# Residual and bias seeded into PSUM ahead of the up projection, LayerNorm by bn_stats, its passes dealt out anew

## The chip, the cores and the metric

One core of a Trainium2 chip runs the whole program. The metric is the device time of one execution in microseconds (us); before the change the median of 3 runs is 151.52 us (150.98 to 151.83).

## The reference, cut to what matters

```python
# x: (64, 64, 512) fp32; stream: (64,) in {1, 2}; E = 3 experts, H = 512, BN = 256
Wd, bd, Wu, bu = W_down[stream], b_down[stream], W_up[stream], b_up[stream]
h = einsum('bsh,bhk->bsk', x, Wd) + bd[:, None, :]
h = gelu(h, approximate=False)
h = einsum('bsk,bkh->bsh', h, Wu) + bu[:, None, :]
h = x + h
mean = mean(h, axis=-1); var = mean(square(h - mean), axis=-1)
h = (h - mean) * rsqrt(var + 1e-5)
out = h * ln_w[stream][:, None, :] + ln_b[stream][:, None, :]
```

Each of the 64 batches (64 rows of 512) chooses the weights of one expert.

## The kernel before, in words

**Tiling.** The batches are sorted by expert at the start, and two batches of one expert make a tile of 128 rows; room for an odd count gives 33 tiles. Every tile passes through the same stages. Each matmul product is made of three float32r products (high x high, high x low, low x high), so each operand is kept as a rounded high half and a low rest.

**Stages of tile t.** SyncE loads `x_sb` (8 buffers). TensorE transposes it into PSUM (`transpose_x`, four 128x128), ScalarE copies the high half (`x_hi`), VectorE makes the low half (`x_lo`), TensorE multiplies (`down`, 12 matmuls of 256 columns into `h_ps`), VectorE adds `b_down` (`down_bias`), ScalarE applies Gelu (`gelu`), TensorE transposes (`transpose_g`, two), ScalarE and VectorE split again (`g_hi`, `g_lo`), TensorE multiplies (`up`, 6 matmuls of 512 columns into `y_ps`, two banks). GpSimd has meanwhile made `xb` = x + `b_up` (`add_bias`, four tiles ahead).

**LayerNorm of tile t.** VectorE: `residual` (L560) adds `y_ps` and `xb` into `r` and sums it; `minus_mean` (L567). ScalarE: `square` (L407) with an accumulated sum, `centre` (L415). VectorE: `variance` (L573). GpSimd: `power` (L334, to the -0.5) and `scale` (L343, by `ln_w`). VectorE: `shift` (L597) multiplies by `rstd` and adds `ln_b` into `res`. SyncE and ScalarE each store half of `res`.

**What sets the order.** Every engine runs a list written out by hand: a `body(t, c)` per tile, some unrolled at either end, the rest in a hardware loop over eight tiles. Engines meet by semaphores alone, and each engine takes its list strictly in order. In `body(t)` TensorE issues `transpose_g(t)`, `down(t+1)`, `transpose_x(t+3)`, `up(t)`. VectorE: `residual(t-1)`, `variance(t-2)`, `g_lo(t)`, `minus_mean(t-1)`, `down_bias(t+1)`, `x_lo(t+2)`, `shift(t-3)`. ScalarE: `g_hi(t-1)`, a store, `square(t-2)`, `gelu(t)`, `x_hi(t+2)`, `centre(t-2)`. GpSimd: `scale(t)`, `power(t)`, `add_bias(t+4)`.

**The start.** The bias and LayerNorm vectors are broadcast to 128 rows by DMA, in SyncE's queue between the loads of x: `b_down` (L267), then `b_up` (L270), `ln_w` (L273), `ln_b` (L276). `add_bias` begins with `pool.wait_ge(bu_in, 16)`. TensorE runs 11 matmuls on the identity after the sort's matmul (L663) and 3 after the first transposes (L722). **The end** is written out for the last three tiles: the last two are scaled on VectorE (`scale_last`).

Of the kernel before, what the change touches and what calls it, by code (L numbers as in the profile page):

```python
# [25 lines left out]
def adapter_program(nc, x, itok, w_down, b_down, w_up, b_up, ln_w, ln_b, out):  # L26
# [27 lines left out]
    WARM_UPS_BEFORE, WARM_UPS_AFTER = 11, 3  # L54

    with ExitStack() as ctx:
# [242 lines left out]
        def _(pool):  # L299
# [37 lines left out]
            def scale(t, c):  # L337

                e = expert_of(pool, t)
                pool.wait_ge(centred_ready, t + 1)  # L340
                if from_tile(t, DEEP):
                    pool.wait_ge(res_ready, t - DEEP + 1)
                pool.tensor_tensor(scaled[:, c % DEEP, :], centred[:, c % PAR, :], lnw_rows[:, ds(e * H, H)],  # L343
                                   ALU.mult).then_inc(scaled_ready, 1)
# [428 lines left out]
```

## Time and profile before

| | |
|---|---|
| Median of 3 runs | 151.52 us (150.98 to 151.83) |
| Span of the profiled execution | 150.9 us |
| TensorE (PE) busy, matmul | 127.5 us, 84% |
| VectorE (DVE) busy | 124.2 us, 82% |
| GpSimd (POOL) busy | 108.7 us, 72% |
| ScalarE (ACT) busy | 89.5 us, 59% |
| Mean granted TensorE clock | 0.962 of full speed |
| DMA | 23.10 MB, 153 GB/s on average |

The profile gives for its execution the span from the first to the last instruction; the median of the unprofiled runs is 0.6 us above it, and no other time of that execution is given. Busy matmul time is modelled at its ends, so a busy PE is not PE at its peak; starts are what tells the pace. Idle time of an engine names what it waited for last. In the rows "a<-b" is what is written from what.

### The profile page before, as it was taken

What the parts mean: (1) busy time and instruction counts of PE and PEld (TensorE: products, weight loads), DVE (VectorE), ACT (ScalarE), POOL (GpSimd) and SP (SyncE); (2) the same over time, 40 slices, a digit from 0 to 9 for tenths busy, and PEclk for the clock granted to TensorE, in tenths of its full rate; (3) what the DMA queues carried; (4) which work ended last, traced back from release to release, by engine and by line L of the source; (5) the groups of instructions that cost most, each with busy time, mean ns of one, the idle gap of its engine ahead of it and who ended that gap; (6) DMA issues with size and microseconds to landing.
All of it is one profiled execution on the core that took longest, in us unless ns stands there. A gap on an engine that the chain in (4) does not pass through costs nothing.

```text
span 150.9 us, 4104 instructions
## 1 busy us (share of the span) xinstructions
PE 127.5 (84%) x822; PEld 111.2 (74%) x823; DVE 124.2 (82%) x299; ACT 89.5 (59%) x205; POOL 108.7 (72%) x112
## 2 busy tenths in 40 slices
PE   0038564999999999999999999999999999999640
PEld 0037564999989998988988888888888888897310
DVE  0486343656699999998999999899999999999895
ACT  3261234257777676666666676777676767665531
POOL 3263080198888888988988888888888888889641
PEclk9999786599999999999999999999999999999998
DMA  4930899999755445444445555545554222221455
GB/s 127 309 125 15 250 277 300 270 246 262 206 173 172 141 139 143 139 141 141 139 139 149 155 154 151 154 147 153 156 160 119 70 70 70 74 72 35 104 139 141
DMA packets 13469, 23.10 MB, mean 153 GB/s; under 512 B 2320, under 2 KB 3856, under 8 KB 13456
## 3 DMA queue, kind: packets, MB, share of 16 engines
q1 hardware_dynamic: 9840, 17.72, 41.2%
q10 hardware_dynamic: 3616, 5.25, 12.6%
q8 instruction: 4, 0.07, 0.2%
q14 instruction: 9, 0.07, 0.2%
HBM read 14.57 MB, written 8.65 MB: 154 GB/s over the span
## 4 chain that ended last, share of the span: by engine, by line
DVE 48%; issue 17%; DVEq 12%; PE 10%; DMA 7%; SPq 3%; POOL 1%; ACT 0%; ACTq 0%
DVE res L597 19%; DVE r L560 13%; DVEq L184 8%; DVE hb L547 5%; PE h_ps L689 5%; DMA bd_rows<-in_L_cond_b_down_dram 4%; PE y_ps L715 3%; DMA itok_all_i<-in_itok_B_dram 3%; DVE gT_lo L553 3%; DVE xT_lo L540 2%; PE xT_ps L677 1%; SPq L255 1%; DVE even_count L504 1%; DVE var_eps L573 1%; DVEq L597 1%
## 5 line engine op out<-in xcount | busy, mean ns | idle before, releaser
L343 POOL TENSOR_TENSOR scaled<-centred,lnw_rows 128x512 f32<-128x512 f32 x31 | 40.8, 1316 | 14.9 <-ACT centred L415 8.2
L328 POOL TENSOR_TENSOR xb<-x_sb,bu_rows 128x512 f32<-128x512 f32 x33 | 42.6, 1297 | 7.1 <-DMA bu_rows<-in_L_cond_b_up_dram 7.1
L597 DVE SCALAR_TENSOR_TENSOR res<-scaled,rstd,lnb_rows 128x512 f32<-128x512 f32 x33 | 44.2, 1339 | 1.0 <-POOL rstd L334 0.5
L407 ACT ACTIVATE sq_junk<-r,r_nmean 128x512 f32<-128x512 f32 x33 | 23.9, 724 | 34.4 <-DVE r_nmean L567 34.4
L390 ACT CAST xT_hi<-xT_ps 128x512 fp32r<-128x512 f32 x33 | 18.7, 567 | 11.6 <-PE xT_ps L677 11.6
L540 DVE TENSOR_TENSOR xT_lo<-xT_ps,xT_hi 128x512 fp32r<-128x512 f32 x33 | 22.5, 682 | 3.3 <-ACT xT_hi L390 3.3
L689 PE MATMUL h_ps<-wd_hi,xT_hi 128*128 x132 | 24.9, 312 | 0.0
L715 PE MATMUL y_ps<-wu_hi,gT_hi 128*128 x66 | 23.9, 444 | 0.7 <-ACT gT_hi L400 0.7
L560 DVE SCALAR_TENSOR_TENSOR r<-y_ps,xb 128x512 f32<-128x512 f32 x33 | 22.4, 679 | 2.4 <-PE y_ps L715 1.4
L415 ACT ACTIVATE centred<-r,r_nmean 128x512 f32<-128x512 f32 x31 | 22.4, 723 | 1.4 <-DVE r_nmean L567 1.4
L677 PE MATMUL xT_ps<-ident,x_sb 128*128 128x128 f32 x132 | 20.7, 281 | 2.5 <-DMA x_sb<-in_x_dram 2.5
L334 POOL TENSOR_TENSOR rstd<-var_eps,half_neg 128x1 f32<-128x1 f32 x33 | 18.6, 565 | 4.0 <-DVE var_eps L573 4.0
L689 PE MATMUL h_ps<-wd_lo,xT_hi 128*128 x132 | 21.5, 286 | 0.0
L689 PE MATMUL h_ps<-wd_hi,xT_lo 128*128 x132 | 21.4, 285 | 0.0
L547 DVE TENSOR_TENSOR hb<-h_ps,bd_rows 128x256 f32<-128x256 f32 x33 | 14.0, 425 | 9.0 <-DMA bd_rows<-in_L_cond_b_down_dram 3.3
L715 PE MATMUL y_ps<-wu_hi,gT_lo 128*128 x66 | 20.8, 396 | 0.4 <-DVE gT_lo L553 0.4
L715 PE MATMUL y_ps<-wu_lo,gT_hi 128*128 x66 | 21.1, 401 | 0.0
L689 PEld LDWEIGHTS h_ps<-wd_hi,xT_hi 128*128 128x128 f32 x132 | 18.8, 198 | 0.0
L689 PEld LDWEIGHTS h_ps<-wd_lo,xT_hi 128*128 128x128 f32 x132 | 18.5, 194 | 0.0
L689 PEld LDWEIGHTS h_ps<-wd_hi,xT_lo 128*128 128x128 f32 x132 | 18.3, 193 | 0.0
L677 PEld LDWEIGHTS xT_ps<-ident,x_sb 128*128 128x128 f32 x132 | 15.9, 144 | 2.8 <-issue 2.7
L698 PE MATMUL gT_ps<-ident,g 128*128 128x128 f32 x66 | 13.9, 293 | 4.3 <-ACT g L395 4.3
(65 smaller groups left out, 141.6 us busy)
## 6 DMA issues: line engine op xcount, KB each, us to landing
x_sb<-in_x_dram SPq DMA_DIRECT2D x66, 128.0 KB, 3.0
out_dram<-res ACTq DMA_DIRECT2D x33, 128.0 KB, 2.3
out_dram<-res SPq DMA_DIRECT2D x33, 128.0 KB, 2.6
wu<-in_L_cond_W_up_dram SPq DMA_DIRECT2D x3, 512.0 KB, 7.1
wd<-in_L_cond_W_down_dram ACTq DMA_DIRECT2D x2, 512.0 KB, 5.7
bu_rows<-in_L_cond_b_up_dram SPq DMA_DIRECT2D x1, 768.0 KB, 8.8
lnw_rows<-in_L_cond_ln_w_dram SPq DMA_DIRECT2D x1, 768.0 KB, 9.5
lnb_rows<-in_L_cond_ln_b_dram SPq DMA_DIRECT2D x1, 768.0 KB, 10.7
```

Source lines behind the costliest of these rows:

```text
L328: pool.tensor_tensor(xb[:, c % DEEP, :], x_sb[:, c % FAR, :], bu_rows[:, ds(e * H, H)], ALU.add).then_inc(xb_ready, 1)
L343: pool.tensor_tensor(scaled[:, c % DEEP, :], centred[:, c % PAR, :], lnw_rows[:, ds(e * H, H)], ALU.mult).then_inc(scaled_ready, 1)
L390: act.copy(xT_hi[:, c % PAR, :], xT_ps[c % PAR][:]).then_inc(xhi_ready, 1)
L407: act.activation(sq_junk[:], r[:, c % DEEP, :], ACT.Square, bias=r_nmean[:, c % DEEP:c % DEEP + 1], accum_out=sq_sum[:, c % DEEP:c % DEEP ...
L415: act.activation(centred[:, c % PAR, :], r[:, c % DEEP, :], ACT.Identity, bias=r_nmean[:, c % DEEP:c % DEEP + 1]).then_inc(centred_ready, 1)
L540: dve.tensor_tensor(xT_lo[:, c % PAR, :], xT_ps[c % PAR][:], xT_hi[:, c % PAR, :].bitcast(F32), ALU.subtract).then_inc(xlo_ready, 1)
L547: dve.tensor_tensor(hb[:, c % PAR, :], h_ps[c % PAR][:, 0:BN], bd_rows[:, ds(e * BN, BN)], ALU.add).then_inc(hb_ready, 1)
L560: dve.scalar_tensor_tensor(out=r[:, c % DEEP, :], in0=y_ps[c % PAR][:], scalar=1.0, in1=xb[:, c % DEEP, :], op0=ALU.mult, op1=ALU.add, acc ...
L597: dve.scalar_tensor_tensor(out=res[:, c % FAR, :], in0=scaled[:, c % DEEP, :], scalar=rstd[:, c % DEEP:c % DEEP + 1], in1=lnb_rows[:, ds(e ...
L677: mm = pe.transpose(xT_ps[c % PAR][:, chunk], x_sb[:, c % FAR, chunk], ident[:])
L689: mm = pe.matmul(h, x_half[:, c % PAR, k * P:(k + 1) * P], w_half[:, ds(w0 + k * BN, BN)], start=(w_half is wd_hi and x_half is xT_hi and ...
L715: mm = pe.matmul(y_ps[c % PAR][:], g_half[:, c % PAR, k * P:(k + 1) * P], w_half[:, ds(w0 + k * H, H)], start=(n == 0 and k == 0), stop=(n ...
```

## The change

- TensorE no longer starts `y_ps` afresh. `y_ps` has four banks; at the start 16 matmuls on the identity (in place of the 11 warm-up ones) write every element of the four banks. For each tile ScalarE copies `xb` into the bank (`seed`), and `up` adds onto it, all six matmuls with `start=False`, after a wait for `seeded`.
- `h_ps` and `gT_ps` now share a bank (`hg_ps`), columns 0 to 255 and 256 to 511.
- `residual`, `minus_mean` and ScalarE's `square` and `centre` are gone. VectorE runs `bn_stats` on the PSUM bank, `bn_aggr` for mean and variance, adds eps, and makes `scaled` = (y - mean) x `ln_w` straight from PSUM. ScalarE multiplies by `rstd` (`rescale`), GpSimd adds `ln_b` (`shift`). For the last two tiles VectorE does both in one instruction (`shift_last`).
- GpSimd's `shift` runs one tile late (`shift(t-1)`, `power(t)`, `add_bias(t+4)`), and ahead of its loop it waits for `ln_b`, where it waited for `ln_w`.
- VectorE reads four expert numbers with one load per tile in place of two loads.
- The lags of the stores grow (14 to 16, 5 to 6).

```diff
-            warm_up(WARM_UPS_BEFORE)
+            for bank in y_ps:
+                for k in range(H // P):
+                    mm = pe.matmul(bank[:, k * P:(k + 1) * P], ident[:], ident[:], start=(k == 0), stop=(k == H // P - 1),
+                                   skip_group_check=True)
+                mm.then_inc(banks_set, 1)
...
             def up(t, c, e):
 
                 w0 = e * (KB * H)
-                if from_tile(t, PAR):
-                    pe.wait_ge(r_ready, t - PAR + 1)
                 pe.wait_ge(ghi_ready, t + 1)
                 if isinstance(t, int) and t == 0:
                     pe.wait_ge(w_hi_ready, 2 * E)
+                pe.wait_ge(seeded, t + 1)
...
-                        mm = pe.matmul(y_ps[c % PAR][:], g_half[:, c % PAR, k * P:(k + 1) * P],
-                                       w_half[:, ds(w0 + k * H, H)], start=(n == 0 and k == 0),
-                                       stop=(n == 2 and k == KB - 1))
+                        mm = pe.matmul(y_ps[c % YBANKS][:], g_half[:, c % PAR, k * P:(k + 1) * P],
+                                       w_half[:, ds(w0 + k * H, H)], start=False,
+                                       stop=(n == 2 and k == KB - 1), skip_group_check=True)
```

ScalarE:

```diff
-            def square(t, c):
...
-            def centre(t, c):
...
+            def seed(t, c):
+
+                act.wait_ge(xb_ready, t + 1)
+                if from_tile(t, YBANKS):
+                    act.wait_ge(scaled_ready, t - YBANKS + 1)
+                else:
+                    act.wait_ge(banks_set, YBANKS)
+                act.copy(y_ps[c % YBANKS][:], xb[:, c % DEEP, :]).then_inc(seeded, 1)
+
+            def rescale(t, c):
+
+                act.wait_ge(scaled_ready, t + 1)
+                act.wait_ge(rstd_ready, t + 1)
                 if from_tile(t, PAR):
-                    act.wait_ge(scaled_ready, t - PAR + 1)
+                    act.wait_ge(res_ready, t - PAR + 1)
+                act.activation(normed[:, c % PAR, :], scaled[:, c % DEEP, :], ACT.Copy,
+                               scale=rstd[:, c % DEEP:c % DEEP + 1]).then_inc(normed_ready, 1)
...
             gelu(0, 0)
             wu_high(2)
+            seed(0, 0)
             g_hi(0, 0)
             x_hi(2, 2)
 
             def body(t, c):
+
+                seed(t, c)
 
                 if from_tile(t, 2):
                     g_hi(t - 1, c - 1)
                 if from_tile(t, STORE_B_LAG):
                     store(t - STORE_B_LAG, c - STORE_B_LAG)
-                if from_tile(t, 2):
-                    square(t - 2, c - 2)
                 gelu(t, c)
                 x_hi(t + 2, c + 2)
-                if from_tile(t, 2):
-                    centre(t - 2, c - 2)
+                if from_tile(t, 3):
+                    rescale(t - 3, c - 3)
...
             last = TILES - 1
             g_hi(last - 2, last - 2)
-            square(last - 3, last - 3)
+            seed(last - 1, last - 1)
             gelu(last - 1, last - 1)
-            centre(last - 3, last - 3)
+            rescale(last - 4, last - 4)
+            store(last - 7, last - 7)
             g_hi(last - 1, last - 1)
+            seed(last, last)
+            gelu(last, last)
+            rescale(last - 3, last - 3)
             store(last - 6, last - 6)
-            centre(last - 2, last - 2)
-            square(last - 2, last - 2)
-            gelu(last, last)
+            g_hi(last, last)
+            rescale(last - 2, last - 2)
             store(last - 5, last - 5)
-            g_hi(last, last)
```

GpSimd:

```diff
-            pool.wait_ge(lnw_in, 16)
+            pool.wait_ge(lnb_in, 16)
 
             def body(t, c):
-                scale(t, c)
+                if exists(t - 1):
+                    shift(t - 1, c - 1)
                 power(t, c)
                 add_bias(t + DEEP, c + DEEP)
...
             for t in range(TILES - DEEP, TILES):
-                if t < TILES - 2:
-                    scale(t, t)
+                if t - 1 < LAST:
+                    shift(t - 1, t - 1)
                 power(t, t)
```

VectorE:

```diff
+            def stats(t, c):
+
+                dve.wait_ge(y_ready, t + 1)
+                dve.bn_stats(r_stats[:, c % DEEP, :], y_ps[c % YBANKS][:]).then_inc(stats_ready, 1)
...
+            def scale(t, c, e=None):
...
+                dve.wait_ge(mv_ready, t + 1)
+                if from_tile(t, DEEP):
+                    dve.wait_ge(normed_ready, t - DEEP + 1)
+                dve.scalar_tensor_tensor(out=scaled[:, c % DEEP, :], in0=y_ps[c % YBANKS][:],
+                                         scalar=r_mv[:, c % DEEP, 0:1], in1=lnw_rows[:, ds(e * H, H)],
+                                         op0=ALU.subtract, op1=ALU.mult).then_inc(scaled_ready, 1)
...
             def body(t, c):
 
+                near = experts_near(t) if from_tile(t, 2) and exists(t + 1) else [None] * 4
                 if exists(t - 1):
-                    residual(t - 1, c - 1)
-                if exists(t - 2):
-                    variance(t - 2, c - 2)
+                    stats(t - 1, c - 1)
                 if exists(t):
                     g_lo(t, c)
                 if exists(t - 1):
-                    minus_mean(t - 1, c - 1)
+                    dve.wait_ge(stats_ready, t)
                 if exists(t + 1):
-                    down_bias(t + 1, c + 1)
+                    down_bias(t + 1, c + 1, near[3])
+                if exists(t - 1):
+                    mean_var(t - 1, c - 1)
+                if exists(t - 1):
+                    variance(t - 1, c - 1)
                 if exists(t + 2):
                     x_lo(t + 2, c + 2)
-                if exists(t - 3):
-                    shift(t - 3, c - 3)
+                if exists(t - 1):
+                    scale(t - 1, c - 1, near[1])
...
             last = TILES - 1
...
+            stats(last - 1, last - 1)
             g_lo(last, last)
...
+            dve.wait_ge(stats_ready, last)
+            mean_var(last - 1, last - 1)
+            scale(last - 1, last - 1, e_last[1])
             variance(last - 1, last - 1)
...
+            stats(last, last)
+            dve.wait_ge(stats_ready, last + 1)
+            mean_var(last, last)
+            shift_last(last - 1, e_last[1])
             variance(last, last)
...
+            scale(last, last, e_last[0])
+            shift_last(last, e_last[0])
```

## Rows read from the trace of the kernel before

**Rows 1.** The page: TensorE's busy time, and the chain that ended last, by engine.

```profile
PE 127.5 (84%) x822; PEld 111.2 (74%) x823; DVE 124.2 (82%) x299; ACT 89.5 (59%) x205; POOL 108.7 (72%) x112
DVE 48%; issue 17%; DVEq 12%; PE 10%; DMA 7%; SPq 3%; POOL 1%; ACT 0%; ACTq 0%
```

**Rows 2.** Timeline of TensorE: start us, us, engine line op, tiles, count.

```profile
31.17 0.38 PE L698 MATMUL gT_ps<-ident,g 128*128 128x128 f32 x2
...
34.64 0.38 PE L698 MATMUL gT_ps<-ident,g 128*128 128x128 f32 x2
...
36.28 0.60 PE L677 MATMUL xT_ps<-ident,x_sb 128*128 128x128 f32 x4
36.64 0.71 PE L715 MATMUL y_ps<-wu_hi,gT_hi 128*128 x2
...
55.48 0.38 PE L698 MATMUL gT_ps<-ident,g 128*128 128x128 f32 x2
...
134.32 0.38 PE L698 MATMUL gT_ps<-ident,g 128*128 128x128 f32 x2
...
141.90 0.44 PE L698 MATMUL gT_ps<-ident,g 128*128 128x128 f32 x2 [0.81 <-ACT g L395]
```

**Rows 3.** Timeline of VectorE: the same instruction in mid-kernel and near the end.

```profile
87.67 1.40 DVE L597 SCALAR_TENSOR_TENSOR res<-scaled,rstd,lnb_rows 128x512 f32<-128x512 f32 x1
...
145.14 0.74 DVE L597 SCALAR_TENSOR_TENSOR res<-scaled,rstd,lnb_rows 128x512 f32<-128x512 f32 x1
```

**Rows 4.** Groups of instructions, 40 to 140 us: busy us, mean ns, idle before, releaser.

```profile
L343 POOL TENSOR_TENSOR scaled<-centred,lnw_rows 128x512 f32<-128x512 f32 x29 | 38.2, 1318 | 14.1 <-ACT centred L415 7.4 <-DVE res L597 6.6
L328 POOL TENSOR_TENSOR xb<-x_sb,bu_rows 128x512 f32<-128x512 f32 x28 | 36.3, 1296 | 0.0
...
L540 DVE TENSOR_TENSOR xT_lo<-xT_ps,xT_hi 128x512 fp32r<-128x512 f32 x28 | 19.1, 681 | 0.0
L560 DVE SCALAR_TENSOR_TENSOR r<-y_ps,xb 128x512 f32<-128x512 f32 x28 | 19.0, 678 | 0.0
...
L334 POOL TENSOR_TENSOR rstd<-var_eps,half_neg 128x1 f32<-128x1 f32 x28 | 15.5, 552 | 0.0
...
L547 DVE TENSOR_TENSOR hb<-h_ps,bd_rows 128x256 f32<-128x256 f32 x28 | 11.9, 425 | 4.2 <-issue 1.1 <-PE h_ps L689 0.6
...
L553 DVE TENSOR_TENSOR gT_lo<-gT_ps,gT_hi 128x256 fp32r<-128x256 f32 x28 | 11.4, 408 | 0.0
L395 ACT ACTIVATE g<-hb 128x256 f32<-128x256 f32 x28 | 11.3, 403 | 0.4 <-DVE hb L547 0.4
...
L400 ACT CAST gT_hi<-gT_ps 128x256 fp32r<-128x256 f32 x28 | 10.0, 358 | 0.0
```

**Rows 5.** Timeline of ScalarE: two 512-column instructions back to back.

```profile
84.04 0.56 ACT L390 CAST xT_hi<-xT_ps 128x512 fp32r<-128x512 f32 x1
...
84.50 0.72 ACT L415 ACTIVATE centred<-r,r_nmean 128x512 f32<-128x512 f32 x1
```

**Rows 6.** Timeline of the start, three engines.

```profile
25.89 0.37 ACT L400 CAST gT_hi<-gT_ps 128x256 fp32r<-128x256 f32 x1
...
28.40 1.20 PE L715 MATMUL y_ps<-wu_hi,gT_hi 128*128 x2
...
29.75 5.04 POOL L328 TENSOR_TENSOR xb<-x_sb,bu_rows 128x512 f32<-128x512 f32 x4 [7.09 <-DMA bu_rows<-in_L_cond_b_up_dram]
```

**Rows 7.** The page's DMA issues: queue, count, KB each, us to landing.

```profile
lnb_rows<-in_L_cond_ln_b_dram SPq DMA_DIRECT2D x1, 768.0 KB, 10.7
```

**Rows 8.** Timeline of TensorE: its two restarts after a pause.

```profile
16.88 1.08 PE L677 MATMUL xT_ps<-ident,x_sb 128*128 128x128 f32 x4 [2.52 <-DMA x_sb<-in_x_dram]
...
24.65 0.69 PE L698 MATMUL gT_ps<-ident,g 128*128 128x128 f32 x2 [3.14 <-ACT g L395]
```

**Rows 9.** Windows of 0.1 us: length, PE busy (count), granted clock, DMA share, GB/s.

```profile
20.00:20.10 0.10, 0.10 (x3) 0.86 0.41 82
...
30.20:30.30 0.10, 0.10 (x2) 0.67 0.58 164
```

**Rows 10.** Timeline of VectorE: the last instruction of the program.

```profile
148.71 0.75 DVE L597 SCALAR_TENSOR_TENSOR res<-scaled,rstd,lnb_rows 128x512 f32<-128x512 f32 x1
```

More of the change, by code:

```diff
@@ L38, in adapter_program @@
     TO_EVEN = 1.5 * 2 ** 24
+    LAST = TILES - 2
     FAR = 8
@@ L335, in power, with shift @@
                                    ALU.pow).then_inc(rstd_ready, 1)
-            def scale(t, c):
+            def shift(t, c):
                 e = expert_of(pool, t)
[L340 to L344, printed above, removed]
+                pool.wait_ge(normed_ready, t + 1)
+                if from_tile(t, FAR):
+                    pool.wait_ge(stored[c % FAR], landed_count(t - FAR, c))
+                pool.tensor_tensor(res[:, c % FAR, :], normed[:, c % PAR, :], lnb_rows[:, ds(e * H, H)],
+                                   ALU.add).then_inc(res_ready, 1)
             pool.wait_ge(bu_in, 16)
@@ L382, in store @@
                     batch = place(t)
-                act.wait_ge(res_ready, t + 1)
+                if isinstance(t, int) and t >= LAST:
+                    act.wait_ge(last_ready, t - LAST + 1)
+                else:
+                    act.wait_ge(res_ready, t + 1)
                 act.dma_start(out[ds(batch, 1), :, :].rearrange("a s h -> (a s) h"), res[S:P, c % FAR, :],
@@ L532, in _, with experts_near @@
             e_last = [expert_of(dve, TILES - 1 - i) for i in range(EARLY)]
+            near_regs = [dve.alloc_register(f"near{i}") for i in range(4)]
+            def experts_near(t):
+                dve.reg_load(near_regs, tile_expert[0:1, ds(t - 2, 4)])
+                return [dve.snap(reg, min_val=0, max_val=E - 1) for reg in near_regs]
             dve.wait_ge(w_hi_ready, E)
@@ L588, in shift, with mean_var @@
+            def mean_var(t, c):
+                dve.bn_aggr(r_mv[:, c % DEEP, :], r_stats[:, c % DEEP, :]).then_inc(mv_ready, 1)
+            def variance(t, c):
+                dve.wait_ge(mv_ready, t + 1)
+                dve.tensor_scalar(var_eps[:, c % DEEP:c % DEEP + 1], r_mv[:, c % DEEP, 1:2], LN_EPS, None,
+                                  ALU.add).then_inc(var_ready, 1)
+            def scale(t, c, e=None):
                 if e is None:
                     e = expert_of(dve, t)
-                if isinstance(t, int) and t >= TILES - 2:
-                    dve.wait_ge(last_scaled, t - (TILES - 2) + 1)
-                else:
-                    dve.wait_ge(scaled_ready, t + 1)
@@ L594, in shift @@
[L594 to L599 removed]
+                if isinstance(t, int) and t == 0:
+                    dve.wait_ge(lnw_in, 16)
@@ new lines, in scale, with shift_last @@
+                dve.wait_ge(mv_ready, t + 1)
+                if from_tile(t, DEEP):
[3 more added lines that the diff above has]
+                                         op0=ALU.subtract, op1=ALU.mult).then_inc(scaled_ready, 1)
+            def shift_last(t, e):
+                dve.wait_ge(scaled_ready, t + 1)
+                dve.wait_ge(rstd_ready, t + 1)
+                dve.wait_ge(stored[t % FAR], landed_count(t - FAR, t))
+                dve.scalar_tensor_tensor(out=res[:, t % FAR, :], in0=scaled[:, t % DEEP, :],
+                                         scalar=rstd[:, t % DEEP:t % DEEP + 1], in1=lnb_rows[:, ds(e * H, H)],
+                                         op0=ALU.mult, op1=ALU.add).then_inc(last_ready, 1)
```

111 lines of the change are left out of this document (34 added, 77 removed).

## The prediction, made before the changed kernel ran

> **What bounds the kernel now.** I read the page first. TensorE and VectorE are both busy over four fifths of the span, and the chain that ended last runs mostly through VectorE, with TensorE at 10% [rows 1]. So VectorE looks like the bound. The next view, TensorE's timeline, says by how much. The two transposes `transpose_g(t)` open each body, so their starts are the clock of the kernel [rows 2]. From tile 1 (31.17) to tile 8 (55.48) there are 7 periods of 3.473 us, all alike (34.64 - 31.17 = 3.47); at their beginning the chain of waits holds TensorE's pieces alone, one behind the other. So 3.47 us is TensorE's floor. From tile 8 to tile 30 (134.32) 22 periods take 78.84 us, 3.584 each: there VectorE sets the pace, only 0.11 us above TensorE's floor. The last two periods (134.32 to 141.90) take 3.79 each, though their bodies have no `transpose_x`. This is the first thing to see: whatever is taken off VectorE, the middle can give back 0.11 us a tile and no more.
>
> Why VectorE is full shows in one instruction: `shift` takes 1.40 us beside GpSimd's work and 0.74 when GpSimd is quiet [rows 3]. It has two SBUF inputs; `residual` and `x_lo`, with one PSUM and one SBUF input, take 0.68 in every execution [rows 4].
>
> **The change part by part.**
>
> *VectorE.* Out go `residual` (0.68), `minus_mean`, one small accumulator read and `shift` (1.41 on average). In come `bn_stats`, `bn_aggr` and `scale`. `scale` reads PSUM and SBUF like L560: 0.68. `bn_stats` on 128x512 of PSUM is not in the trace. Bounds: 0.41 below (L553, half the columns), 1.40 above (the dearest pass); I take 0.68, the price of the two passes over 512 PSUM columns [rows 3, 4]. `bn_aggr` and the eps: small instructions, together 0.3. The sum is 0.68 + 0.41 (`g_lo`) + 0.43 (`down_bias`) + 0.3 + 0.68 (`x_lo`) + 0.68 = 3.18 us at most, since neighbours overlap a little, against 3.47 [rows 4]. VectorE stops being the bound; only a `bn_stats` above about 1.0 us would make it one again. No steady VectorE instruction has two SBUF inputs any more, so the blocking with GpSimd goes.
>
> *ScalarE.* The risk is its order: `seed(t+1)` now stands in front of `g_hi(t)`. The loop that must close once per tile is `gelu(t)` 0.40, `x_hi` 0.56, `rescale` 0.72, `seed` 0.56, `g_hi` 0.36, then on VectorE `g_lo` 0.41 and `down_bias` 0.43, then `gelu(t+1)`. `rescale` I price as `centre` (0.72, one per-row operand), `seed` as `x_hi` (0.56), both from 0.4 to 0.9 by the nearest rows [rows 4, 5]. A back-to-back ScalarE instruction starts 0.1 us before the last has ended (84.50 against 84.04 + 0.56) [rows 5]. Sum 3.44, less five overlaps of about 0.09, plus three handovers of about 0.05: 3.15 us. That is under 3.47, slack 0.3 us. The store's issue between `g_hi` and `gelu` is covered by the two VectorE passes; where that cover is gone it would cost up to 0.5.
>
> *GpSimd.* `shift` 1.32 (as L343), `power` 0.55, `add_bias` 1.30: 3.17 us, as before [rows 4]. Its queue is in order too: its input comes from the end of ScalarE's body and `xb` must be back before the next `seed`: 3.2 us out of 3.47. It holds, with 0.25 us to spare; behind a late `seed` stand `g_hi`, the store and `gelu`, and behind these TensorE.
>
> So in the middle TensorE is the bound: 29 periods from tile 1 to tile 30 at 3.473 = 100.7 us against 103.15 (31.17 to 134.32): gain 2.4 us. I take off 0.2 for the three jumps of the loops. The last two periods lack `transpose_x`, which costs 0.36 from start to start (36.28 to 36.64), 0.44 with the slower matmul behind it: 3.03 each, 6.06 against 7.58, gain 1.5 us [rows 2].
>
> *The start, where the change costs.* Before, `up(0)` needs only `g_hi(0)`, done at 26.26, and begins at 28.40. `xb(0)` is needed later, by `residual`. GpSimd cannot start on it before `b_up` has landed, 29.75, and four take 5.04 us, so `xb(0)` is there at 31.0 [rows 6]. After, `up(0)` waits for `seed(0)`, which waits for `xb(0)`, and `g_hi(0)` stands behind `seed(0)` on ScalarE. `seed` 31.1 to 31.65, `g_hi` to 32.0: `up(0)` starts at 32.05, 3.65 us later. Behind it TensorE, in order, holds `transpose_x(3)`, `transpose_g(1)` and everything else. Nothing hides this: TensorE is the bound from here to the end.
>
> The pause does more. At its restart at 16.88 TensorE ran at the lower of its two clock levels, 1.2 GHz, and 2.4 GHz came back at 20.0, 3.1 us after; after the restart at 24.65 it came back at 30.25, 5.6 us after [rows 8, 9]. Before, `up(0)` and what follows has only 28.40 to 30.25 = 1.85 us at the low level. After, TensorE stands still from 28.7 to 32.05, and it will then be low for 3.1 to 5.6 us. Each slow microsecond does half the work, so the extra loss is (3.1 - 1.85)/2 = 0.6 to (5.6 - 1.85)/2 = 1.9 us. I take 1.35. Start in all: 3.65 + 1.35 = 5.0 us (4.3 to 5.5). The Trainium skill (TensorE: Matmul & The Clock Gate, section Part 1: The HAM clock gate) says that the window which decides on the clock runs freely and does not begin with the kernel's work. The two unlike recoveries agree with it; by that rule alone no better value than the whole of 0.6 to 1.9 can be given.
>
> The 16 identity matmuls instead of 11 fit in front of the first x (landing at 16.88): 11 took 4.1 us from 10.25 in the timeline, 16 take 6.0. What they win in clock for `down(0)` is lost in the wait for `b_down`. The wait for `ln_b` (issued at 28.7, 10.7 us to landing [rows 7]) holds GpSimd until 40; `xb(4)` is then ready at 41.9, and `seed(4)` is wanted only at about 46.
>
> *The end.* Before, from `transpose_g(32)` at 141.90 to the end of the span is 9.0 us. `square` leaves the chain, but GpSimd's own chain takes its place. ScalarE has `gelu(32)`, `rescale(29)` (ends 0.35 after `transpose_g(32)`), then GpSimd `shift(29)` 1.3, `power(30)` 0.55, ScalarE `rescale(30)` 0.72, GpSimd `shift(30)` 1.3, `power(31)` 0.55, and `shift_last(31)` 0.75 waits for that, in front of `variance(32)` 0.15, `power(32)` beside `scale(32)` 0.7, `shift_last(32)` 0.75. With ten handovers of 0.05 that is 7.6; hops that overlap take off 0.3, and the last store needs the 1.45 us that it takes now (149.46 to 150.9) [rows 4, 10]: 8.75. Gain 0.25 us.
>
> **Sum** against the span of 150.9: + 5.0 (start) - 2.2 (middle) - 1.5 (last two periods) - 0.25 (end) = + 1.05, span 151.95. The median of the runs is 0.6 above the span; the time is 152.5 us.
>
> **The rivals.**
>
> 1. *No change.* Same mechanism, better luck in two terms: the clock comes back after 3.1 us (- 0.7), and the end's chain is not GpSimd's, since VectorE's wait for `power(31)` is met earlier (down to -1.0). Then + 5.0 - 0.7 - 2.2 - 1.5 - 1.0 = - 0.4 to + 0.5, 151.1 to 152.0 us. For it: both bounds are within the rows. Against it: the end's POOL prices are steady (1.30, 0.55).
>
> 2. *Faster, on the other side.* `b_up` or its first use comes earlier than I read, for example because GpSimd's `xb(0)` is not what `up(0)` meets last. The place is the wait of `up(0)` for `seeded`. Without it the 5.0 us at the start fall to about 0.5, and the rest stands: the span comes to 150.9 + 0.5 - 2.2 - 1.5 - 0.25 = 147.45, the time to 148.0. It decides if `xb(0)` is ready before 27.8. Against it: SyncE's queue is the same up to the load of tile 8, and the trace shows 7.09 us of waiting for this very DMA [rows 6]. A mixture (a pause of half the length, 1.8 us, and a clock that comes back early) gives 149.3 to 150.
>
> 3. *ScalarE or GpSimd as the bound.* If `seed` or `rescale` costs 0.2 more than I priced, or the store's issue is not covered, the loop closes in 3.55 to 3.65 us and the gain of the middle is gone: + 2.2 to + 5, so 154.7 to 157. For it: slack of only 0.25 to 0.3. Against it: every instruction in the loop has a near twin in the rows. The same time would come from a `bn_stats` of 1.3 us.
>
> **How the numbers follow.** Forecast 0.47, rival 1 0.22, rival 2 with its mixtures 0.13, rival 3 0.18. About 0.5% (0.75 us) is what a measurement of this kernel can tell from no change. The forecast's own range is 151.5 to 153.7: 0.3 of its 0.47 lies above 152.3, 0.17 within 0.5%. Slower = 0.30 + 0.18 = 0.48; same = 0.17 + 0.16 of rival 1 + 0.02 of rival 2 = 0.35; faster = 0.06 of rival 1 (a start that costs a little less than its lower bound as well) + 0.11 of rival 2 = 0.17. The range reaches over rival 1 and the low part of rival 3, and leaves out the rest: 150.0 to 155.0.
>
> **What would show it.** Right: TensorE idle for 3 to 3.5 us before L715 of tile 0 with `xb` or `gT_hi` as the releaser; a low clock until 35 to 37.7; starts of `transpose_g` 3.47 apart from tile 2 to 30; `bn_stats` and `scale` near 0.68; VectorE's busy time near 95 us, idle on TensorE's results. Wrong: periods over 3.5 with TensorE waiting for `g`, `gT_hi` or a seed; `up(0)` before 31; an end of under 8 us behind the last `transpose_g`.

## The result: 1.2% slower

The changed kernel takes 153.53 us (median of 4 runs, 153.02 to 153.84) against 151.65 us before: a ratio of 1.012, interval 1.008 to 1.016. Run again later beside other kernels it came out the same: 1.011 (1.004 to 1.019). The span of the profiled execution is 152.0 us, before 150.9. Ratios leave out executions more than 1.5% above the fastest of their kernel, while the medians beside them count all, so in experiments 1, 3 and 5 the two do not match exactly.

The page of the changed kernel, TensorE's and the others' busy time, then the chain that ended last by engine; they answer to [rows 1]:

```profile
PE 126.8 (83%) x832; PEld 114.0 (75%) x833; DVE 110.6 (73%) x266; ACT 83.5 (55%) x172; POOL 107.1 (70%) x112
PE 70%; DMA 9%; DVE 6%; SPq 4%; issue 3%; POOL 2%; ACT 1%; DVEq 1%; POOLq 1%; ACTq 0%
```

VectorE has lost 13.6 us of work, and the chain has moved from VectorE (48% before) to TensorE (70%). TensorE is the bound now, and still the kernel is slower. TensorE's timeline shows where (`transpose_g` is now L716, `up` L732), to be laid beside [rows 2]:

```profile
24.24 0.69 PE L716 MATMUL hg_ps<-ident,g 128*128 128x128 f32 x2 [3.64 <-ACT g L405]
...
31.91 1.21 PE L732 MATMUL y_ps<-wu_hi,gT_hi 128*128 x2 [3.57 <-ACT gT_hi L410]
...
39.30 0.38 PE L716 MATMUL hg_ps<-ident,g 128*128 128x128 f32 x2
...
136.49 0.38 PE L716 MATMUL hg_ps<-ident,g 128*128 128x128 f32 x2
...
139.52 0.38 PE L716 MATMUL hg_ps<-ident,g 128*128 128x128 f32 x2
...
142.56 0.39 PE L716 MATMUL hg_ps<-ident,g 128*128 128x128 f32 x2
```

| stretch | before, us | after, us | difference |
|---|---|---|---|
| to `transpose_g(0)` | 24.65 | 24.24 | -0.4 |
| `transpose_g(0)` to `transpose_g(2)` | 9.99 | 15.06 | +5.1 |
| `transpose_g(2)` to `(30)`, 28 periods | 99.68 (3.560 each) | 97.19 (3.471 each) | -2.5 |
| last two periods | 7.58 | 6.07 | -1.5 |
| behind the last `transpose_g` | 9.00 | 9.44 | +0.4 |
| span | 150.9 | 152.0 | +1.1 |

Each column is one execution. Measured from the start of the span, `transpose_g(2)` comes 4.7 us later than before (39.30 against 34.64).

The start in three engines, beside [rows 6]: GpSimd's `xb`, ScalarE's `seed(0)` (L419) and `g_hi(0)` (L410).

```profile
29.59 4.96 POOL L334 TENSOR_TENSOR xb<-x_sb,bu_rows 128x512 f32<-128x512 f32 x4 [7.21 <-DMA bu_rows<-in_L_cond_b_up_dram]
...
30.89 0.59 ACT L419 COPY y_ps<-xb 128x512 f32<-128x512 f32 x1 [5.20 <-POOL xb L334]
31.41 0.36 ACT L410 CAST gT_hi<-hg_ps 128x256 fp32r<-128x256 f32 x1
```

`b_up` lands, `xb(0)` is made, the bank is seeded, and only then come `g_hi(0)` and, at 31.91, `up(0)`, which ran at 28.40 before. The clock pays as well; windows of 1 us of TensorE (length, busy, granted clock, DMA share, GB/s), to be read against [rows 9]:

```profile
24.00:25.00 1.00, 0.76 (x4) 0.50 0.93 276
...
30.00:31.00 1.00, 0.00 (x0) 0.50 1.02 264
...
35.00:36.00 1.00, 1.00 (x7) 0.50 1.03 281
36.00:37.00 1.00, 1.00 (x9) 0.86 1.00 236
```

The clock was low before this pause: it fell during the wait of 3.64 us ahead of `transpose_g(0)`, as in the kernel before. There it came back at 30.25. Here TensorE stands still from 28.3 to 31.9, restarts at 1.2 GHz, and has 2.4 GHz again at about 36.3, 4.4 us after the restart.

Groups of instructions between 50 and 140 us (count, busy us, mean ns, idle before) answer to [rows 4]:

```profile
L349 POOL TENSOR_TENSOR res<-normed,lnb_rows 128x512 f32<-128x512 f32 x26 | 33.5, 1288 | 10.8 <-ACT normed L427 10.7
L600 DVE SCALAR_TENSOR_TENSOR scaled<-y_ps,r_mv,lnw_rows 128x512 f32<-128x512 f32 x27 | 20.0, 743 | 0.0
L427 ACT ACTIVATE normed<-scaled,rstd 128x512 f32<-128x512 f32 x27 | 19.5, 723 | 0.0
...
L579 DVE BATCH_NORM_STATS2 r_stats<-y_ps 128x6 f32<-128x512 f32 x26 | 18.1, 696 | 7.1 <-issue 6.9
...
L419 ACT COPY y_ps<-xb 128x512 f32<-128x512 f32 x26 | 15.3, 589 | 0.6 <-POOL xb L334 0.5
...
L405 ACT ACTIVATE g<-hb 128x256 f32<-128x256 f32 x26 | 10.9, 418 | 29.3 <-DVE hb L567 29.3
```

`bn_stats` costs 0.70 us, a pass like any other over 512 PSUM columns. ScalarE waits 29.3 us in all for `hb`, 1.1 us a tile; experiment 6 shows how much of that is room. Between 60 and 130 us TensorE is busy for 70.00 of 70.00 us, so in the middle nobody keeps it waiting.

### The profile page after: what moved, and what is told of

Same layout as the page of the kernel before. It is cut to its first block, busy times and chain, and to the rows that moved or that the text cites. A ratio compares the mean times of both kernels' runs of the same rounds, so it can differ in the third digit from the quotient of the medians.

```text
span 152.0 us, 4035 instructions
## 1 busy us (share of the span) xinstructions
PE 126.8 (83%) x832; PEld 114.0 (75%) x833; DVE 110.6 (73%) x266; ACT 83.5 (55%) x172; POOL 107.1 (70%) x112
## 4 chain that ended last, share of the span: by engine, by line
PE 70%; DMA 9%; DVE 6%; SPq 4%; issue 3%; POOL 2%; ACT 1%; DVEq 1%; POOLq 1%; ACTq 0%
PE y_ps L732 29%; PE hg_ps L707 28%; PE xT_ps L695 9%; DMA bu_rows<-in_L_cond_b_up_dram 6%; PE hg_ps L716 4%; DMA itok_all_i<-in_itok_B_dram 3%; SPq L258 2%; DVE own_only L504 2%; SPq L248 1%; POOL res L349 1%; ACT normed L427 1%; DVE tile_expert L533 1%; DVEq L550 1%; POOL rstd L340 1%; SPq L220 1%
## 5 line engine op out<-in xcount | busy, mean ns | idle before, releaser
L349 POOL TENSOR_TENSOR res<-normed,lnb_rows 128x512 f32<-128x512 f32 x31 | 39.9, 1288 | 15.5 <-ACT normed L427 15.3
L579 DVE BATCH_NORM_STATS2 r_stats<-y_ps 128x6 f32<-128x512 f32 x33 | 23.0, 696 | 9.3 <-issue 7.3
L732 PE MATMUL y_ps<-wu_hi,gT_hi 128*128 x66 | 23.9, 444 | 4.2 <-ACT gT_hi L410 4.2
L600 DVE SCALAR_TENSOR_TENSOR scaled<-y_ps,r_mv,lnw_rows 128x512 f32<-128x512 f32 x33 | 24.5, 743 | 0.2
L707 PE MATMUL hg_ps<-wd_hi,xT_hi 128*128 x132 | 24.5, 309 | 0.1
L427 ACT ACTIVATE normed<-scaled,rstd 128x512 f32<-128x512 f32 x31 | 22.4, 723 | 1.6 <-POOL rstd L340 1.6
L419 ACT COPY y_ps<-xb 128x512 f32<-128x512 f32 x33 | 19.5, 590 | 5.7 <-POOL xb L334 5.7
L340 POOL TENSOR_TENSOR rstd<-var_eps,half_neg 128x1 f32<-128x1 f32 x33 | 18.1, 549 | 6.2 <-DMA lnb_rows<-in_L_cond_ln_b_dram 5.1
L707 PE MATMUL hg_ps<-wd_hi,xT_lo 128*128 x132 | 21.2, 284 | 0.0
L707 PE MATMUL hg_ps<-wd_lo,xT_hi 128*128 x132 | 21.2, 284 | 0.0
L732 PE MATMUL y_ps<-wu_hi,gT_lo 128*128 x66 | 21.2, 403 | 0.0
L732 PE MATMUL y_ps<-wu_lo,gT_hi 128*128 x66 | 21.2, 402 | 0.0
L573 DVE TENSOR_TENSOR gT_lo<-hg_ps,gT_hi 128x256 fp32r<-128x256 f32 x33 | 13.6, 412 | 8.4 <-ACT gT_hi L410 8.3
L707 PEld LDWEIGHTS hg_ps<-wd_hi,xT_hi 128*128 128x128 f32 x132 | 18.6, 197 | 0.3 <-issue 0.3
L707 PEld LDWEIGHTS hg_ps<-wd_lo,xT_hi 128*128 128x128 f32 x132 | 18.2, 193 | 0.0
```

Of the source, the lines that this page charges most:

```text
L340: pool.tensor_tensor(rstd[:, c % DEEP:c % DEEP + 1], var_eps[:, c % DEEP:c % DEEP + 1], half_neg[:], ALU.pow).then_inc(rstd_ready, 1)
L349: pool.tensor_tensor(res[:, c % FAR, :], normed[:, c % PAR, :], lnb_rows[:, ds(e * H, H)], ALU.add).then_inc(res_ready, 1)
L419: act.copy(y_ps[c % YBANKS][:], xb[:, c % DEEP, :]).then_inc(seeded, 1)
L427: act.activation(normed[:, c % PAR, :], scaled[:, c % DEEP, :], ACT.Copy, scale=rstd[:, c % DEEP:c % DEEP + 1]).then_inc(normed_ready, 1)
L579: dve.bn_stats(r_stats[:, c % DEEP, :], y_ps[c % YBANKS][:]).then_inc(stats_ready, 1)
L600: dve.scalar_tensor_tensor(out=scaled[:, c % DEEP, :], in0=y_ps[c % YBANKS][:], scalar=r_mv[:, c % DEEP, 0:1], in1=lnw_rows[:, ds(e * H, H ...
```

## Experiments

All times are medians beside the kernel before on the same chip; the ratio is to that kernel.

### 1. Is it the wait for xb(0)?

```diff
 def seed(t, c):
+    first = isinstance(t, int) and t < DEEP
-    act.wait_ge(xb_ready, t + 1)
+    act.wait_ge(x_in[t], 32) if first else act.wait_ge(xb_ready, t + 1)
...
-    act.copy(y_ps[c % YBANKS][:], xb[:, c % DEEP, :])
+    act.copy(y_ps[c % YBANKS][:], x_sb[:, t, :] if first else xb[:, c % DEEP, :])
```

> The changed kernel with b_up left out for tiles 0 to 3: their banks are seeded straight from x_sb, so that the start doesn't wait for the b_up rows. Theory A (the new wait of up(0) for xb(0) and the low clock behind it cost the 5.1 us at the start, and everything else of the change gains): the start is back where it was before the change, transpose_g(2) at 34.6 to 35.2 instead of 39.3, no wait of 3.6 us ahead of the first up; the time falls by 4.3 to 5 us, to 148.5 to 149.3, under the kernel before by 2.2 to 3 us. Rival B (the four banks, the bank matmuls or some wait for ln_b cost the start just as much): transpose_g(2) stays above 37.5 and the time above 151.5.

The edit also adds waits that keep `x_sb` and `xb` from being overwritten too soon; they are not shown. Measured: 149.0, 150.3, 152.7 and 153.5 us, median 151.49, ratio 0.984 (0.976 to 0.993). The trace is of the execution of 152.7 us. `transpose_g(2)` starts at 34.28, as expected. But the gain is smaller than expected, and in the trace a second stall appears that the changed kernel doesn't have. Timeline of this kernel (`power` L343, `add_bias` L337, `seed` L426, `g_hi` L413, `down` L714, `up` L739):

```profile
39.38 0.56 POOL L343 TENSOR_TENSOR rstd<-var_eps,half_neg 128x1 f32<-128x1 f32 x1 [4.67 <-DMA lnb_rows<-in_L_cond_ln_b_dram]
...
39.92 1.26 POOL L337 TENSOR_TENSOR xb<-x_sb,bu_rows 128x512 f32<-128x512 f32 x1
...
41.21 0.59 ACT L426 COPY y_ps<-xb 128x512 f32<-128x512 f32 x1 [0.45 <-POOL xb L337]
41.73 0.37 ACT L413 CAST gT_hi<-hg_ps 128x256 fp32r<-128x256 f32 x1
...
42.24 0.73 PE L739 MATMUL y_ps<-wu_hi,gT_hi 128*128 x2 [2.25 <-ACT gT_hi L413]
...
44.36 1.20 PE L714 MATMUL hg_ps<-wd_hi,xT_hi 128*128 x4
```

GpSimd stood before `ln_b` until 39.4; `xb(4)` is behind it, `seed(4)` behind `xb(4)`, `g_hi(3)` behind `seed(4)` on ScalarE, `up(3)` behind that. The stall was followed by the low clock (granted 0.50 from 44 to 46), so that four matmuls of `down` took 1.20 us instead of 0.72. The two periods around it, 6.32 and 4.69 us, are 4.1 us longer than two of 3.47. How far the clock explains the spread of the four executions isn't shown, as only one was traced. In the changed kernel this second trap is covered by the first, as everything comes 5 us later.

### 2. With the second wait moved as well

```diff
-pool.wait_ge(lnb_in, 16)
 def body(t, c):
+    if isinstance(t, int) and t == 1:
+        pool.wait_ge(lnb_in, 16)
     if exists(t - 1):
         shift(t - 1, c - 1)
```

> As the first experiment (b_up left out for tiles 0 to 3), and GpSimd waits for ln_b only ahead of its first shift, behind xb(4). Theory A (two waits lie at the start, the second hidden behind the first: with the first gone, the wait for ln_b stood in front of xb(4) and so of seed(4) and g_hi(3), and took back 2.3 us): the stall of 2.25 us at up(3) goes or falls under 0.6 us, transpose_g(4) starts by about 41.8 where it was 44.1, and the time is 4.5 to 5.5 us under the changed kernel of this call. Rival (something else took it, ln_b's own first use only comes later): shift(0) then holds GpSimd just as long and the stall moves by one tile, gain under 3.5 us.

Measured: 148.24 us, ratio 0.979 (0.974 to 0.983), 5.2 us under the changed kernel measured with it (below); all four executions lie between 148.0 and 148.3. `transpose_g(4)` starts at 39.97. A rest of 0.55 us of stall has moved to `up(4)`: `shift(0)` is now the instruction that waits for `ln_b`. From `transpose_g(2)` to `(30)` it takes 97.84 us, against 101.08 in the trace of experiment 1; by the ratios, 0.979 against 0.984, the second repair is worth 0.8 us, within the two intervals. Part of the start is the clock and not the edit: in this execution the granted clock stayed at 1.00 through the whole start, and `transpose_g(2)` starts at 32.99, 1.3 us ahead of experiment 1. So the start's loss is the two loads, what is queued behind them, and the clock. The changed kernel measured with it:

> The changed kernel itself, for comparison on one chip with the others of this call: 1.0 to 1.3% above the kernel before, as it was; the time around the span 1.8 us, as in every run of which both are given.

It took 153.45 us, ratio 1.011 (1.004 to 1.019), its profiled span 151.8 us at a time of 153.67. The time around the span is 1.9 us in that execution and 1.8 us for the kernel before (151.51 at a span of 149.7).

### 3. How much of it is the clock?

```diff
+for _ in range(8):
+    pe.matmul(y_ps[3][:, 0:P], ident[:], ident[:], start=False, stop=True, skip_group_check=True)
 up(0, 0, e0)
```

> The changed kernel with 8 matmuls on the identity (added onto a bank that is seeded later) in the pause ahead of up(0). The wait itself stays. Theory A (of the 5.1 us about 1.1 to 1.4 are the clock, which came back at 36.3, 4.4 us after TensorE's restart): the clock is back by about 32, up(0) still starts at 31.9, and the time falls by 1.0 to 1.6 us, to 152.0 to 152.5. Rival (the clock's part is an artefact of the moment, all of it is the wait): within 0.4 us of 153.5.

Measured: 151.43 us, ratio 0.995 (0.988 to 1.001); the changed kernel has 1.012. That is a gain of some 2.6 us, more than the 1.0 to 1.6 expected. TensorE's timeline of this kernel, and its windows:

```profile
27.94 2.84 PE L748 MATMUL y_ps<-ident 128*128 128x128 f32 x16
31.22 0.73 PE L732 MATMUL y_ps<-wu_hi,gT_hi 128*128 x2 [0.43 <-ACT gT_hi L410]
...
36.63 0.38 PE L716 MATMUL hg_ps<-ident,g 128*128 128x128 f32 x2
```

```profile
29.00:30.00 1.00, 1.00 (x8) 0.60 0.92 277
...
31.00:32.00 1.00, 0.78 (x3) 1.00 1.12 262
```

The clock comes back before 30, during the added matmuls, and `up(0)` finds it high.

From `up(0)` to `transpose_g(2)` it takes 5.41 us at full clock, 7.39 in the changed kernel, and 6.24 in the kernel before, which ran its first 1.85 us low. The whole low stretch costs 2.0 us, of which the change adds 7.39 - 6.24 = 1.15. Work that computes nothing, put where TensorE would wait, buys back more than that. The other 0.7 us of the traced execution isn't the clock: `up(0)` starts at 31.22 instead of 31.91, since GpSimd could begin `xb(0)` at 28.88 instead of 29.59.

### 4. The loads moved into the idle time of the DMA engines, in both kernels

```diff
 load_w_up(sp, 0)
+sp.dma_start(bd_rows[:], rows_of(b_down, P)).then_inc(bd_in, 16)
+sp.dma_start(bu_rows[:], rows_of(b_up, P)).then_inc(bu_in, 16)
 sp.wait_ge(slots_ready, 2)
...
 load(1, 1, entries(1, 0, 2))
-sp.dma_start(bd_rows[:], rows_of(b_down, P)).then_inc(bd_in, 16)
...
 load(2, 2, entries(2, 0, 2))
-sp.dma_start(bu_rows[:], rows_of(b_up, P)).then_inc(bu_in, 16)
```

> The changed kernel with the loads of b_down and b_up issued right behind the first W_up, while the sort still runs and the DMA engines move 15 to 130 GB/s, instead of between the loads of x. Theory A: neither hb(0) (3.1 us for b_down) nor seed(0) (b_up) waits any more; up(0) can start near 25, when the last W_up is split, and the time falls by 6.5 to 8.5 us to 145 to 147. Rival (the DMA engines are the limit of the start whatever the order, so x, W_up or ln_w and ln_b come later by as much as b_up comes earlier): gain under 3 us, time over 150.5.

> The kernel before with the same early loads of b_down and b_up. It never waited for b_up ahead of up(0), so only hb(0) gains: 2.5 to 3.5 us, to 148 to 149. Theory A says that without the wait at the start the change as such is a gain: the changed kernel with early loads is then faster than this one by 2.5 to 3.5 us (2.5 us in the middle, 1.5 in the last two periods, less what the end loses). Rival (the change's middle is worth nothing on the clock): the two differ by less than 1 us.

Measured: the changed kernel with early loads 145.99 us, ratio 0.961 (0.956 to 0.966); the kernel before with early loads 149.07 us, ratio 0.980 (0.975 to 0.985). The difference between the two is 3.1 us, in the range that the theory gave. TensorE in the changed kernel with early loads:

```profile
21.63 0.44 PE L716 MATMUL hg_ps<-ident,g 128*128 128x128 f32 x2 [0.99 <-ACT g L405]
...
24.79 0.73 PE L732 MATMUL y_ps<-wu_hi,gT_hi 128*128 x2 [0.39 <-ACT gT_hi L410]
26.14 0.70 PE L732 MATMUL y_ps<-wu_lo,gT_hi 128*128 x2 [0.62 <-DVE wu_lo L231]
```

From `transpose_g(0)` on no pause is over 1 us, and the granted clock stays at 1.00; what is left are the low half of the last W_up and x. At the start the change still loses 0.85 us: `transpose_g(2)` starts at 31.07, in the kernel before with early loads at 30.22. The sign of the whole change thus depends on the place of the two bias loads: with them where they were, +1.2%; with them early in both kernels, 145.99 against 149.07, 2% faster.

### 5. The end

```diff
-LAST = TILES - 2
+LAST = TILES - 3
...
 g_hi(last, last)
-rescale(last - 2, last - 2)
...
+variance(last - 1, last - 1)
 scale(last - 1, last - 1, e_last[1])
-variance(last - 1, last - 1)
+shift_last(last - 2, e_last[2])
...
+variance(last, last)
 shift_last(last - 1, e_last[1])
-variance(last, last)
```

> The changed kernel with tile 30 too finished on VectorE (shift_last(30)), so that rescale(30) and shift(30) leave ScalarE and GpSimd, and variance before scale and shift_last. Theory A (behind the last transpose_g the end is GpSimd's chain: shift(29), power(30), rescale(30), shift(30), power(31), with VectorE waiting 1.7 us for rstd(31)): GpSimd runs power(30), power(31) back to back, the last VectorE instruction starts 1.0 to 1.3 us sooner after the last transpose_g than the 7.0 us of the changed kernel, and the time falls by 1.0 to 1.3 us. Rival (VectorE itself or the stores set the end, and the chain is only beside it): under 0.4 us.

The end of the changed kernel (`shift` L349, `power` L340, `rescale` L427, `shift_last` L609), beside [rows 10]:

```profile
145.11 0.72 ACT L427 ACTIVATE normed<-scaled,rstd 128x512 f32<-128x512 f32 x1 [1.64 <-POOL rstd L340]
...
146.01 1.26 POOL L349 TENSOR_TENSOR res<-normed,lnb_rows 128x512 f32<-128x512 f32 x1 [0.98 <-ACT normed L427]
...
147.23 0.55 POOL L340 TENSOR_TENSOR rstd<-var_eps,half_neg 128x1 f32<-128x1 f32 x1
147.95 0.75 DVE L609 SCALAR_TENSOR_TENSOR res<-scaled,rstd,lnb_rows 128x512 f32<-128x512 f32 x1 [1.73 <-POOL rstd L340]
...
149.57 0.75 DVE L609 SCALAR_TENSOR_TENSOR res<-scaled,rstd,lnb_rows 128x512 f32<-128x512 f32 x1
```

With the edit:

```profile
142.11 0.38 PE L716 MATMUL hg_ps<-ident,g 128*128 128x128 f32 x2
...
144.04 1.06 POOL L340 TENSOR_TENSOR rstd<-var_eps,half_neg 128x1 f32<-128x1 f32 x2
...
148.14 0.75 DVE L608 SCALAR_TENSOR_TENSOR res<-scaled,rstd,lnb_rows 128x512 f32<-128x512 f32 x1
```

The two `power` run back to back, and the last VectorE instruction starts 6.03 us behind the last `transpose_g` instead of 7.01: 0.98 us, just under the 1.0 to 1.3 expected. GpSimd's chain did set the end. The ratio, 0.995 (0.990 to 1.000) where the changed kernel has 1.012, points the same way. But the 12 executions of this kernel spread from 149.4 to 153.1 us, and their median of 152.07 us is 0.3% above the kernel before. So the size is read from the trace, and the gain in time is not shown by this experiment alone.

### 6. How much room has ScalarE's loop?

```diff
 seed(t, c)
+if from_tile(t, 2):
+    act.wait_ge(junk_done, t - 1)
+act.copy(act_junk[:], xb[:, c % DEEP, :]).then_inc(junk_done, 1)
```

> The changed kernel with one more 512-column copy on ScalarE in each body of tiles 1 to 30, behind seed and ahead of g_hi (about 0.6 us). Theory A, as predicted (the loop gelu, x_hi, rescale, seed, g_hi, g_lo, down_bias closes in 3.15 us against TensorE's 3.47, so its slack is 0.3 us): the period of transpose_g rises to 3.70 to 3.85 us and the time by 6 to 11 us. Rival (ScalarE idles 1.1 us a tile ahead of gelu, and that whole idle time is slack): the period stays under 3.52 and the time rises by less than 1.5 us.

GpSimd also waits for the added copy before it overwrites `xb` (not shown). Measured: 157.47 us, ratio 1.040 (1.034 to 1.046). Timeline of this kernel (`transpose_g` L723, `seed` L423, the added copy L459):

```profile
81.17 0.38 PE L723 MATMUL hg_ps<-ident,g 128*128 128x128 f32 x2
...
81.78 0.59 ACT L423 COPY y_ps<-xb 128x512 f32<-128x512 f32 x1
...
82.30 0.62 ACT L459 COPY act_junk<-xb 128x512 f32<-128x512 f32 x1
...
82.82 0.37 ACT L414 CAST gT_hi<-hg_ps 128x256 fp32r<-128x256 f32 x1
...
84.01 0.42 ACT L409 ACTIVATE g<-hb 128x256 f32<-128x256 f32 x1 [0.82 <-DVE hb L574]
...
84.83 0.38 PE L723 MATMUL hg_ps<-ident,g 128*128 128x128 f32 x2
```

The mean of 28 periods is 3.64 us, below the 3.70 to 3.85 expected: most are 3.61 to 3.66, a few 3.5, a few 3.8 to 4.0. The copy adds 0.52 from start to start (82.30 to 82.82), so the loop without it is 3.64 - 0.52 = 3.12 us: the predicted 3.15. Between 80.37 and 84.01 ScalarE and VectorE run this loop without a gap, so it is the bound here. The time rose by some 4 us over the changed kernel (1.040 against 1.012) and not by 6 or more, as I had priced the copy at its whole length. The idle time of 0.8 us ahead of `gelu` stays while the loop is the bound: it is the time of `g_lo` and `down_bias`, and no slack. Idle time inside a loop doesn't tell the room; the sum around it does.

### 7. How much room has VectorE?

```diff
 dve.wait_ge(y_ready, t + 1)
+dve.bn_stats(r_stats2[:], y_ps[c % YBANKS][:])
 dve.bn_stats(r_stats[:, c % DEEP, :], y_ps[c % YBANKS][:]).then_inc(stats_ready, 1)
```

> The changed kernel with bn_stats run twice on every tile (0.70 us more of VectorE, start to start 0.62). The prediction said that a bn_stats above about 1.0 us would make VectorE the bound again, by a sum of whole durations; from start to start the trace gives 2.83 us of VectorE work a tile, which with the extra makes 3.45, still just under 3.47. By the start-to-start sum: period 3.47 to 3.55, time up by 0.3 to 2.5 us (the end alone holds one more pass). By the prediction's sum of durations (3.28 + 0.70 = 3.98 less little): period 3.7 or more, time up by 6 us or more.

Measured: 160.82 us, ratio 1.062 (1.056 to 1.068); 28 periods from `transpose_g(2)` (38.60) to `(30)` (141.80) of 3.686. The start-to-start sum of 3.45 was too low by 0.24. The time rose by over 7 us, which is what the sum of durations asked for (6 us or more); but that sum, 3.98, is 0.3 above the measured period, so neither sum is right. The chain of waits names something that is no pass at all: the sequencer's load of the expert numbers. In the changed kernel, VectorE ahead of `bn_stats`, and that load (ns min/median/max):

```profile
84.26 0.74 DVE L600 SCALAR_TENSOR_TENSOR scaled<-y_ps,r_mv,lnw_rows 128x512 f32<-128x512 f32 x1
85.49 0.70 DVE L579 BATCH_NORM_STATS2 r_stats<-y_ps 128x6 f32<-128x512 f32 x1 [0.49 <-issue]
```

```profile
L550 DVEq TENSOR_LOAD <-tile_expert x30: 350/1198/1304, 38.9 to 139.3; - x30
```

In the changed kernel the wait of 0.49 us is covered by the period of 3.47. Next, the load in its old form.

```diff
-near = experts_near(t) if from_tile(t, 2) and exists(t + 1) else [None] * 4
+near = [None] * 4
```

> As the experiment with bn_stats twice, but the expert numbers are read as in the kernel before, by two loads of one number each (0.31 us) instead of one load of four (median 1.2 us) at the head of the body. Theory A (the load of four holds bn_stats back: with bn_stats twice VectorE's 3.45 us start to start and up to 0.5 us of that load make the 3.69 us measured): the period falls to 3.45 to 3.57 us and the time to 154 to 157.5. Rival (the load is beside the work, VectorE's passes themselves make 3.69): within 1.5 us of 160.8.

This went the other way: 165.88 us, ratio 1.095 (1.090 to 1.100), period 3.81. So the theory that the load of four is the dear form falls. Two loads of 0.31 us each stand in the queue behind the waits of the instructions ahead, where no pass covers them: `down_bias` starts late by 0.35 us, and the chain of waits holds the other ahead of `scale`. In that kernel:

```profile
86.38 0.42 DVE L568 TENSOR_TENSOR hb<-hg_ps,bd_rows 128x256 f32<-128x256 f32 x1 [0.35 <-issue]
```

What stands is that VectorE's tile takes 0.24 us more than its passes with one load and 0.36 with two, and that the chain of waits puts register loads in these gaps. No run is without them, so their price is read and not shown by an experiment. What sets the load of four to 0.35 or 1.2 us is open.

### 8. Why was VectorE the bound before?

```diff
-dve.scalar_tensor_tensor(out=res, in0=scaled, scalar=rstd, in1=lnb_rows, op0=ALU.mult, op1=ALU.add)
+dve.tensor_scalar(res, scaled, rstd, None, ALU.mult, ALU.add, accum_out=one_sum)
```

> The kernel before, with ln_b left out of shift except in the last two tiles: a multiply by rstd with an accumulated sum, one SBUF input in place of two. Theory A (VectorE set the pace of the middle by 0.11 us a tile because the two-input pass stood still beside GpSimd): the pass takes 0.7 us or less beside GpSimd in place of 1.40, the periods of transpose_g fall from 3.58 to 3.47 to 3.50, and the time falls by 2 to 3 us. Rival (GpSimd or the order of ScalarE set the pace): the pass gets shorter and the period stays above 3.54.

Measured: 147.42 us, ratio 0.977 (0.969 to 0.984). Groups of this kernel between 50 and 130 us, and its `transpose_g` (L703):

```profile
L603 DVE TENSOR_SCALAR_CACHE_REDUCE res<-scaled,rstd 128x512 f32<-128x512 f32 x23 | 16.9, 736 | 0.0
```

```profile
124.02 0.38 PE L703 MATMUL gT_ps<-ident,g 128*128 128x128 f32 x2
127.49 0.38 PE L703 MATMUL gT_ps<-ident,g 128*128 128x128 f32 x2
130.97 0.38 PE L703 MATMUL gT_ps<-ident,g 128*128 128x128 f32 x2
```

The pass takes 0.74 where it took 1.40 [rows 3], and the period is TensorE's 3.47. The time falls by 4.0 us, more than the 2 to 3 expected: by the trace 2.4 in the middle, 1.1 in the last two periods and 1.0 at the end (8.0 us behind the last `transpose_g`), which I had left out. The traced start is 0.8 us shorter too (9.21 against 9.99), with a clock that is low only from 26 to 30; the edit doesn't touch that. Taking one SBUF input from one pass thus gives the whole of the change's gain in the middle. But this kernel leaves `ln_b` out, and where it could be added at no cost isn't shown. The Trainium skill (SBUF — State Buffer, section Who interferes with whom) says that a VectorE instruction with two SBUF inputs and a GpSimd instruction that reads SBUF shut each other out; the 1.40 and 0.74 us agree.

### 9. A version that beats both

> Three edits to the changed kernel together: early loads of b_down and b_up, GpSimd's wait for ln_b moved behind its first body (first use is shift(0)), and the end with tile 30 on VectorE. If the terms are independent: the early loads gave 146.0 us; the small stall of tile 3 goes (0.25 us), the end gives 1.0 to 1.3: 144.4 to 144.9 us. If the end's gain is taken by the stores, 145.5 to 146.

The changed kernel with the early loads, the later wait for `ln_b` and the new end takes 144.49 us (143.94 to 145.38), ratio 0.954 (0.948 to 0.959): 7.1 us under the kernel before beside it. The terms add up as independent ones.

## Why the prediction was right, and where its terms were off

- *Sign and reason.* Slower, by the wait of `up(0)` for `seeded`, was the likeliest case. Experiments 1, 2 and 4 take that wait away in two ways, and each time the change becomes a gain.
- *Middle.* TensorE's floor of 3.473 us a tile: measured 3.471. Last two periods: predicted 3.03, measured 3.03 and 3.04.
- *Start.* Predicted 5.0 us; measured 4.7 by the start of `transpose_g(2)`. (The 5.1 in the table count from `transpose_g(0)`, which came 0.4 earlier.) Its parts: `up(0)` predicted at 32.05, measured at 31.91; clock predicted 1.35 (0.6 to 1.9), measured 1.15.
- *The wait for `ln_b`* was rightly priced at nothing in this kernel, but only beside the first wait. I had seen it land at 40 with `seed(4)` wanted at 46; that cover of about 5 us was the start's own loss. Uncovered, in the traced execution of experiment 1, it is a stall of 2.25 us, and with the clock behind it the two periods lose 4.1 us. By the ratios of experiments 1 and 2 it is 0.8 us, within the intervals, so its price in a usual execution stays open.
- *End.* Off by 0.7 us: predicted 8.75 (a gain of 0.25), measured 9.44 (a loss of 0.4). The chain was the right one. What was too small is in the main the handover: I took ten of 0.05 us, and those into GpSimd's `shift` and from `power` to VectorE take 0.17 (145.83 to 146.01, 147.78 to 147.95); `rescale(29)` ended 0.51 us behind `transpose_g(32)` instead of 0.35; the last store took 1.68 us instead of 1.45.
- *The sum, and luck in it.* Against the profiled execution of before it was +1.05, and +1.1 was measured. Part of that is luck: the start was 0.3 too high and the middle's gain 0.3 too low, which made up for the end's 0.7.
- *Time around the span.* I added 0.6 us, the distance from the profiled span to the median of other runs. The time around the span is 1.7 to 2.0 us in nearly every execution that shows both, 2.4 at most. By that the profiled execution of before took about 152.7 us, 1 us above its median, though no time of it is given. So the sum was compared with an execution that was longer than most: by the medians the change costs 1.9 us and not 1.1, and the forecast of 152.5 us came out 1.0 low. Which term holds these 0.8 us isn't shown. The kernel before with early loads has the same middle (3.568), last periods (7.59) and end (8.88), which leaves the start as the likely place.
- *ScalarE's loop.* 3.15 us predicted, 3.12 by experiment 6.
- *VectorE.* `bn_stats` 0.68 predicted, 0.70 measured; `scale` 0.68 predicted, 0.74 measured; unlike L560 it takes a per-row scalar, as do the passes of 0.74 us in [rows 3] and experiment 8, but this cause wasn't tested. The forecast of 95 us busy was a plain slip: 33 tiles at the predicted 3.18 alone give 105; measured 110.6. The threshold (a bound above 1.0 us of `bn_stats`) lies between 0.70 and 1.4, by experiment 7, where 1.4 us gave a period of 3.69; nearer I can't say.
- *Rivals.* The first asked for an end shorter by 1 us, the second for an `xb(0)` before 27.8 (it came at 30.9), the third for a middle of 3.55 or more: none came about.

## What to carry to other kernels

When a step is fused into an accumulator, its operands are needed before the matmuls and not behind them: look up when the first one lands, and what is queued behind the instruction that now waits for it. In a kernel whose bound engine runs without a gap, a pause at the start is paid in full, and a second time by the clock where it stays low longer (3.5 and 1.15 us here); loads that are needed early belong into the time in which the DMA engines idle. Ask of a wait that costs nothing what covers it, since a repair of the first trap uncovers the second.
